# First feed-forward tile's gate and up groups set behind the last attention slot, with a new memory layout for the second part

**Trace summary.** How to read it: one execution, slowest core, us unless ns; L and a number is a source line. 1 busy time by engine, 2 the same in 40 slices (tenths; PEclk the granted TensorE clock), 3 DMA queues, 4 the chain that set the end, 5 groups by cost and what they waited for, 6 DMA issues and landing times.

```text
span 2768.8 us, 75681 instructions; the slowest of 8 cores (2742.8 to 2768.8 us)
## 1 busy us (share of the span) xinstructions
PE 2517.9 (91%) x29254; PEld 1442.6 (52%) x29254; DVE 1698.4 (61%) x2962; ACT 1175.9 (42%) x1669; POOL 747.6 (27%) x791
## 2 busy tenths in 40 slices
PE   5899999888998998896549999999999999999998
PEld 3566666666666666664424444444444444444443
DVE  2477777777777778877735555455455455455553
ACT  3666666665666666564312222222222222222221
POOL 3455655554565555555200000000000000000000
PEclk8999999999999999998679999999999999999999
DMA  9444455445545544543632213212212212212212
GB/s 181 123 135 126 119 151 154 126 117 162 145 127 144 141 126 136 164 136 107 218 106 61 65 39 69 65 39 69 65 39 69 65 39 69 65 39 69 65 39 54
DMA packets 320684, 278.69 MB, mean 101 GB/s; under 512 B 260944, under 2 KB 273360, under 8 KB 319696
## 3 DMA queue, kind: packets, MB, share of 16 engines
q1 hardware_dynamic: 316448, 258.06, 34.1%
q0 software_dynamic: 3888, 15.80, 3.4%
HBM read 180.54 MB, written 46.14 MB: 82 GB/s over the span
## 4 chain that ended last, share of the span: by engine, by line
PE 81%; DVE 7%; issue 6%; DMA 2%; POOL 2%; ACT 1%; DVEq 0%; SPq 0%; POOLq 0%; ACTq 0%
PE Fp L1078 16%; PE Fp L1058 16%; PE Fp L1065 16%; PE Gp L772 6%; PE Fp L927 5%; PE Gp L892 4%; PE Gp L802 4%; PE Gp L789 3%; PE Fp L935 2%; PE Gp L844 2%; DVE x1t L1252 1%; PE Fp L965 1%; DMA wblk<-w 1%; PE Fp L949 1%; PE Fp L954 1%
## 5 line engine op out<-in xcount | busy, mean ns | idle before, releaser
L1615 ACT ACTIVATE sil<-Fp,xsc 128x512 f32<-128x512 f32 x256 | 175.8, 687 | 868.9 <-PE Fp L1058 868.9
L1058 PE MATMUL Fp<-wg,xqfm 128*128 128x512 fp8e4 x2048 | 485.5, 380 | 26.4 <-DMA xqfm<-xq 25.4
L1065 PE MATMUL Fp<-wu,xqfm 128*128 128x512 fp8e4 x2048 | 483.9, 379 | 0.0
L1078 PE MATMUL Fp<-wd,hqfm 128*128 128x512 fp8e4 x2048 | 450.1, 381 | 3.5 <-DMA hqfm<-hq 3.5
L1369 DVE SCALAR_TENSOR_TENSOR h<-Fp,xsc,sil 128x512 f32<-128x512 f32 x256 | 191.9, 750 | 309.7 <-PE Fp L1065 291.9
L753 POOL TENSOR_TENSOR lnv<-lnv,mhalf 128x1 f32<-128x1 f32 x32 | 17.6, 551 | 1344.4 <-DVE lnv L1409 1344.4
L1058 PEld LDWEIGHTS Fp<-wg,xqfm 128*128 128x128 bf16 x2048 | 200.6, 98 | 269.4 <-issue 29.0
L1078 PEld LDWEIGHTS Fp<-wd,hqfm 128*128 128x128 bf16 x2048 | 201.0, 98 | 247.5 <-issue 7.8
L1065 PEld LDWEIGHTS Fp<-wu,xqfm 128*128 128x128 bf16 x2048 | 200.4, 98 | 242.1 <-issue 0.8
L772 PE MATMUL Gp<-xfm,wqkvT 128*128 128x256 bf16 x2048 | 250.6, 276 | 14.6 <-DVE wqkvT L1102 12.0
L772 PEld LDWEIGHTS Gp<-xfm,wqkvT 128*128 128x128 bf16 x2048 | 192.7, 99 | 44.2 <-issue 16.1
(11 more groups left out here) (170 smaller groups left out, 3831.6 us busy)
## 6 DMA issues: line engine op xcount, KB each, us to landing
wblk<-w SPq DMA_DIRECT2D x192, 512.0 KB, 5.5
x1t<-x SPq DMA_DIRECT2D x32, 512.0 KB, 6.2
x1s<-x1t SPq DMA_DIRECT2D x32, 512.0 KB, 3.8
x1g<-x1s SPq DMA_DIRECT2D x32, 512.0 KB, 3.5
out<-ot SPq DMA_DIRECT2D x32, 512.0 KB, 2.6
w8s<-w8o SPq DMA_DIRECT2D x96, 128.0 KB, 5.3
xfm<-xT POOLq DMA_DIRECT2D x15, 512.0 KB, 5.8
wg<-w8s SPq DMA_DIRECT2D x8, 512.0 KB, 10.7
```

The lines of the kernel that those rows point to most:

```text
L1058: r = e.matmul(psg, lhsT=xqfm[:, xb + ic * 128: xb + (ic + 1) * 128], rhs=wg8[:, ic * INNER + cc * 512: ic * INNER + (cc + 1) * 512], star ...
L1065: r = e.matmul(psu, lhsT=xqfm[:, xb + ic * 128: xb + (ic + 1) * 128], rhs=wu8[:, ic * INNER + cc * 512: ic * INNER + (cc + 1) * 512], star ...
L1078: r = e.matmul(psolA if oc == 0 else psolB, lhsT=hqfm[:, kk * 128:(kk + 1) * 128], rhs=wd8[:, kk * 1024 + oc * 512: kk * 1024 + (oc + 1) * ...
L1615: e.activation(out=sil[:, (cc % 2) * 512:(cc % 2) * 512 + 512], in_=psg, func=AF.Silu, scale=xsc[:, 4 + 2 * (t % 2):5 + 2 * (t % 2)]).then ...
```

**Old kernel.**

| | before |
|---|---|
| median of 3 runs | 2782.71 us (2772.87 to 2814.32) |
| profiled execution, its time | 2770.34 us |
| its span, slowest core | 2768.8 us (cores 2742.8 to 2768.8) |
| busy: PE, DVE, ACT, POOL | 91%, 61%, 42%, 27% |
| chain that ended last: PE, DVE, issue, DMA | 81%, 7%, 6%, 2% |
| L1058 gate and L1065 up matmuls, 128x512 | 2048 each, mean 380 and 379 ns |
| L1078 down matmuls | 2048, mean 381 ns |
| L892 output projection matmuls | 512, mean 399 ns |

**Task.**

```python
x = _layernorm(x + attention(x))          # short conv, silu, delta rule, gated norm, W_out
x = _layernorm(x + ffn(x))

def _weight_quant(w):
    scale = 1.0 / jnp.clip(jnp.mean(jnp.abs(w)), 1e-05)
    return jnp.clip(jnp.round(w * scale), -1.0, 1.0) / scale
def _act_quant(x):                        # one scale per token
    scale = 127.0 / jnp.clip(jnp.max(jnp.abs(x), axis=-1, keepdims=True), 1e-05)
    return jnp.clip(jnp.round(x * scale), -128.0, 127.0) / scale
def _bitlinear(x, w):
    return jnp.einsum('bsi,oi->bso', _act_quant(x), _weight_quant(w))
def ffn(x):                               # w_gate, w_up: 4096x1024, w_down: 1024x4096
    gate = jax.nn.silu(_bitlinear(x, w_gate))
    return _bitlinear(gate * _bitlinear(x, w_up), w_down)
# attention, per token and head (16 heads of 64):
#   S = S * exp(g);  delta = (v - S k) * beta;  S = S + k delta;  o = S q
#   h = o * silu(z);  h = h * rsqrt(mean(h*h) + eps) * norm_weight;  out = h @ W_out.T
```

**Change tried.** The layout of the second part is ordered anew, with unused blocks as spacers, so that what the first feed-forward tile needs lies over memory that is free earlier. The reload and the codes of tile 0 move into the last full slot (31). VectorE and ScalarE leave their slots 32 and 33, and what these held is put among the groups of feed-forward tile 0; on TensorE the output projection of the last tile follows its fifth gate and up pair.

```diff
@@ memory of the second part
     wg8 = sB("wg8", [128, 8 * INNER], F8)
     wu8 = sB("wu8", [128, 8 * INNER], F8)
-    wd8 = sB("wd8", [128, 32 * D], F8)
-    x1g = [sB("x1g%d" % i, [128, 1024], F32) for i in range(3)]
+    hq = sB("hq", [128, 4096], BF16)
+    hqfm = sB("hqfm", [128, 4096], BF16)
+    sB("over_small_consts", [128, 1572], BF16)
+    x1g = [sB("x1g%d" % i, [128, 1024], F32) for i in range(2)]
...
+    sB("over_qkvs_even", [128, 1000], BF16)
+    ot = [sB("ot%d" % i, [128, 1024], F32) for i in range(2)]
+    x1g.append(sB("x1g2", [128, 1024], F32))
+    sB("over_gates_and_masks", [128, 9216], BF16)
+    h2 = sB("h2", [128, 4096], F32)
+    sB("over_vtm_to_hn", [128, 9824], BF16)
+    wd8 = sB("wd8", [128, 32 * D], F8)
@@ sync_slot
+        if t == NTT - 1:
+            e.wait_ge(s_mu, NTT - 2)
+            e.wait_ge(s_halo, 4 * NTT)
+            for i in range(2):
+                e.wait_ge(s_x1s[i], 16 * (NTT // 2 - 1))
+                sync_x1g(e, i)
         sync_w(e, t, 1)
...
         sync_w(e, t, 5)
+        if t in (NTT - 1, NTT):
+            sync_xt(e, t - NTT + 1)
@@ sync_ffn
         e.wait_ge(s_x1s[1], 16 * (NTT // 2))
-        sync_x1g(e, 0)
         wait_codes_stored(e, 2)
         e.dma_start(out=wd8[:], in_=w8_d[2]).then_inc(s_w8l[2], 16)
-        sync_xt(e, 0)
...
-            if t + 1 < NTT:
+            if 2 <= t + 1 < NTT:
                 sync_x1g(e, t + 1)
...
-            if t + 1 < NTT:
+            if 2 <= t + 1 < NTT:
                 sync_xt(e, t + 1)
@@ pe_slot (the same for oc2 = 1)
-        u_OUT(e, t - 1, 0)
+        if t < NTT:
+            u_OUT(e, t - 1, 0)
@@ pe_gu
-        if n >= 2:
+        if n == 0:
+            e.wait_ge(s_t1, NTT)
+        elif n == 1:
+            e.wait_ge(s_o, NTT)
+        else:
             e.wait_ge(s_sil, n - 1)
@@ pe_ffn
                 pe_gu(e, t, cc)
+                if t == 0 and cc == 4:
+                    u_OUT(e, NTT - 1, 0)
+                    u_OUT(e, NTT - 1, 1)
@@ v_slot
         v_QK(e, t + 1, 0)
+        if t == NTT - 1:
+            v_xmax(e, 0)
         v_round(e, t, 6, 0)
         v_QK(e, t + 1, 1)
         v_round(e, t, 6, 1)
+        if t == NTT - 1:
+            v_xcodes(e, 0)
@@ v_phase1, and s_phase1 alike
-        for t in range(T0, TN):
+        for t in range(T0, NTT):
@@ v_xquant is split in two
+    def v_xquant(e, t):
+        v_xmax(e, t)      # the row maximum and the scales
+        v_xcodes(e, t)    # the codes, in two operations
@@ v_ffn
+    def v_last(e, cc):
+        p = NTT - 1
+        if cc == 0:
+            v_meansq(e, p)
+        if cc == 1:
+            v_hn(e, p)
+        if cc == 4:
+            for oc2 in range(2):
+                v_OUT(e, p, oc2)
+                v_bn(e, p, oc2)
+            v_stats(e, p)
+
     def v_ffn(e):
-        v_xquant(e, 0)
         for t in range(NTT):
             for cc in range(8):
                 v_h(e, t, cc)
+                if t == 0:
+                    v_last(e, cc)
@@ s_ffn, behind the silu of group n
+                if n == 0:
+                    a_ln(e, NTT - 2)
+                    a_sq(e, NTT - 1)
+                if n == 1:
+                    for i in range(6):
+                        a_w(e, NTT, i)
+                if n == 6:
+                    a_ln(e, NTT - 1)
```

More of the change, by code:

```diff
@@ L261, in build_nc @@
     sil = sB("sil", [128, 2 * 512], F32)
-    h2 = sB("h2", [128, 4096], F32)
     hmx = sB("hmx", [128, 8], F32)
-    hq = sB("hq", [128, 4096], BF16)
-    hqfm = sB("hqfm", [128, 4096], BF16)
     xsc = sB("xsc", [128, 8], F32)
     hsc = sB("hsc", [128, 8], F32)
-    ot = [sB("ot%d" % i, [128, 1024], F32) for i in range(2)]
     bst = sB("bst", [128, 12], F32)
     lnv = sB("lnv", [128, 8], F32)
+    sB("over_qkvs_even", [128, 1000], BF16)
[5 more added lines that the diff above has]
+    wd8 = sB("wd8", [128, 32 * D], F8)
     esB.close()
@@ L1037, in pe_slot @@
         pe_PS(e, t, 1)
-        u_OUT(e, t - 1, 1)
+        if t < NTT:
+            u_OUT(e, t - 1, 1)
         pe_KU(e, t, 1)
@@ L1340, in v_phase1, with v_xmax @@
                 v_wout(e)
-    def v_xquant(e, t):
-        src = x1g[t % 3]
+    def v_xmax(e, t):
         e.wait_ge(s_x1[t % 3], 16 * (t // 3 + 1))
@@ L1347, in v_xquant @@
         e.drain()
-        e.tensor_reduce(out=xsc[:, 0:1], in_=src[:], axis=AX.X, op=ALU.max, apply_absolute_value=True)
+        e.tensor_reduce(out=xsc[:, 0:1], in_=x1g[t % 3][:], axis=AX.X, op=ALU.max, apply_absolute_value=True)
         e.drain()
@@ L1355, in v_xquant, with v_xcodes @@
         e.drain()
-        e.tensor_scalar(out=xqy[:], in0=src[:], scalar1=xsc[:, 2:3], scalar2=MAGIC, op0=ALU.mult,
+    def v_xcodes(e, t):
+        e.tensor_scalar(out=xqy[:], in0=x1g[t % 3][:], scalar1=xsc[:, 2:3], scalar2=MAGIC, op0=ALU.mult,
                         op1=ALU.add).then_inc(s_xqy, 1)
```

**After the run.** The kernel now needs 1.6% less time.

| | before | after |
|---|---|---|
| median | 2798.52 us (4 runs, 2772.87 to 2911.99) | 2734.86 us (4 runs, 2730.85 to 2742.78) |
| profiled execution, span of the slowest core | 2768.8 us | 2729.1 us |
| spans of the cores, mean | 2759.6 us | 2719.2 us |

The ratio of after to before is 0.984 (0.981 to 0.987), so the kernel became 1.6% faster. It is taken from undisturbed runs alone, as are the mean spans given further down, which is why it is nearer to 1 than the ratio of the medians. In a second comparison of the same two kernels it was 0.986 (0.984 to 0.988), 2733.01 us against 2776.78 us.

A forecast was written before the change was run, and what follows sets the result against it. The hand-over was taken as bound by its chain of waits, the other 31 tiles by TensorE at 1.73 us a group. Net 45.0 - 4 - 4 - 2 = 35 to 38 us saved, giving 2742 us, range 2725 to 2762.

The forecast's parts named there:

- 45.0 us removed: Hand-over from attention to feed-forward: the 45.0 us from last attention sum to first gate group, TensorE almost idle, disappear.
- The projection costs about 4 us among full-speed groups: First feed-forward tile: the last output projection gives back about 4 us; five gate and up pairs, about 19 us, cover its input.
- The codes cost up to 4.0 us in slot 31: Last attention slot: making the first tile's activation codes there gives back up to 4.0 us on VectorE, which is on the chain.
- side estimate: First feed-forward tile: five of eight gate and up pairs, 1.73 us a group and a cold first of 3.57, last about 19 us.
- The up codes might limit the start: Start of the first tile: the last up-code load lands at 1373 to 1380 us, a little later with a store wait; 1 us allowed.
- Late input for the third tile: Third feed-forward tile: its input may come late and cost another 1 us.
- The down codes, the other load named: Down-code load: waits for the last store, must land before the second tile's groups end, some 28 us later; took under 18 us.
- The rival with no gain at all: Mixed tile: in-order engines stall on each other and TensorE's clock stays at half, giving back all 37 us: 2780 us; no separate chance.

**Why the kernel became faster, and where the prediction was right and wrong.**

The prediction was 2742 us, 2725 to 2762, within 2% of before. Measured were 2734.86 us and a ratio of 0.984 (0.981 to 0.987), inside the range, and faster by a little more than forecast. The saving forecast was 45.0 - 4 - 4 - 2, that is 35 us, or up to 38 if the allowances were not used up; the mean span of the eight cores fell by 42.7 us, from 2762.9 to 2720.1. Of the 7.7 us between 35 and 42.7, about 3 are the cost of the codes in the slot that they moved to, which was set too high; about 2 are the first pair of groups and 1.8 the cold start (both from core 7), which were not in the sum; and 1.2 are a shorter rest, whose cause is open. The time of 2742 us also starts from 2777 to 2780 us and not from the median of 2782.71 that was known.

The main cause is the idle time of TensorE at the hand-over from attention to feed-forward. Before, 45.0 us passed on core 7 between the start of the last attention sum and the first gate group, with one 5.4 us group of matmuls in them; now the first gate group starts 3.5 us ahead of that sum (2.8 on the mean of the cores). Up to tile 2's first gate group the hand-over fell from 115.6 to 73.1 us on the mean of the cores. With the norm and the projection of the last tile put ahead of the groups again, and the early codes kept, it took 90.2 us and the kernel 2750.48 us: about 25 us of the gain come from making tile 0's codes a slot earlier, about 16 from running its groups beside the norm chain. With the new memory layout alone the kernel took 2775.97 us against 2776.78, so the gain is not the layout's.

Step by step:

- **45.0 us removed, since tile 0's codes don't hang on the last tile's norm.** Right: the idle time was gone in every profile of the changed kernel, and with only the projection put ahead again the hand-over stayed 25.4 us shorter than before.
- **The projection costs about 4 us among full-speed groups, and its input is ready after five pairs.** Right: 3.46 us, with no idle time before it on any core.
- **The codes cost up to 4.0 us in slot 31, where VectorE is on the chain.** This term was mis-sized. The slot grew by 1.0 us on the mean, and was only 0.2 us longer than in the kernel with the new layout alone. VectorE is indeed on the chain: three more reductions, 3.5 us of work, made the slot 2.9 us longer. But the 3.9 us of codes (1411.72 to 1415.67 in the old place) lengthened the slot's first part, up to where ScalarE copies P, by only 2.0 us. VectorE's busy time there rose by 2.5 us on core 7, as a weight operation of 0.7 us moved out of it, and 0.5 us of that filled a wait. The part behind ran 1.1 us shorter on the mean; on core 7 it had a granted clock of 0.82 instead of 0.58.
- **What was not in the sum.** The prediction let the groups start about with the last sum and took nothing for it. The first pair ran 3.5 us ahead of the sum on core 7, as its two PSUM banks are free once VectorE has read them for the product that is added in that sum, and the second pair then waited 1.4 us. And tile 0 no longer starts cold: 1.78 us on core 7. The prediction used the cold first group of 3.57 us in a side estimate, but did not credit its end.
- **The up codes might limit the start, 1 us allowed.** They did not show up as the releaser. Their last load was issued at 1371.8 us and landed at most 10.8 us later, 1382.6, ahead of the first gate group at 1383.37. But on five of the eight cores the groups waited for tile 0's transposing load, which stands behind them in the same queue, 0.5 to 2.6 us. Its issuing took 5.0 to 7.3 us on the eight cores, and that of tile 2's 1.2 us on core 4, so the loads ahead of it may have acted through it; no run tested that.
- **Late input for the third tile, 1 us allowed.** Right in kind. Tile 2's reload stood in the queue behind four transposing loads whose issuing took 13.6 us behind the 4 MB load of the down codes. VectorE waited 5.2 us for it, TensorE 2.6 us on core 4, and its next group ran cold, 3.57 us instead of 1.89. With the reload ahead of that load the gap was gone on all eight cores. Five of those eight then took 71.6 us from the last sum to tile 2, and the changed kernel took 73.1 and 74.9 on the mean of its two profiles, so late input of every kind cost about 1.5 and 3.3 us against the 2 us allowed. The down codes, the other load named, were in time: they landed at 1429.29 on core 7, 16 us ahead of the first down projection.
- **The rival with no gain at all, stalls and a half clock for the whole mixed tile.** It did not come: the granted clock was 1.00 over both tile 0's and tile 1's groups on core 7. In the second profile one core had its first pair slow, 2.1 and 3.1 us instead of 1.7 each, and no more.

The Trainium skill's page "TensorE: Matmul & The Clock Gate", section "Wait — 56ns, not 53.3ns?", gives the start-to-start time of matmuls of 512 columns as 426.7 ns cold and 215.7 ns warm. The trace agrees: eight warm gate matmuls take 1.727 us from start to start, 216 ns each, and on core 4 the eight behind the gap took 3.36, 420 ns each, 2% under the page's cold figure. The Trainium skill's page "DMA: Bandwidth & Descriptors", section "Queues, rings and completion order", says that each engine consumes the descriptors of its ring in the order of the ring. The run with the reload moved ahead of the 4 MB load does not contradict that, but what held the reload back was its issue: on core 4 it was issued at 1426.63, when the four transposing loads had been issued and the 4 MB load had landed (1423.92). The wait of up to 5.2 us went with the order alone.

**What to carry to other kernels.**

At the border of two phases, ask of each input of the next phase which tile it truly needs; if the first tile of the next phase depends on a tile finished long ago, its preparation can move into the last slot and its matmuls can cover the tail chain of the last tile. Price work that is put on a chain engine by the idle time it finds there and by what the later start does to the part behind it, not by its length alone, and test it by adding more of the same. When large loads move with the border, reload the small things that the next tiles wait for ahead of them in the same queue.

**What the runs showed of the hardware.**

- In the first part of slot 31 on core 7, mostly small matmuls, TensorE was 63% busy over 20.8 us before and 58% busy over 22.7 us after, and had a granted clock of 0.59 both times. With the codes in it, the 8 matmuls of the slot's second projection group took 1.9 us instead of 3.6 on core 7. With the layout alone, they took 1.9 us on three of the four cores whose first part was over 22 us long and 2.9 on the fourth, and 3.6 on the four with a first part of 20.8 us. In the kernel before, with 20.7 to 20.8 us on seven cores, they took 3.6 on three and 1.9 to 3.4 on four. So a longer first part went with an earlier full clock, though not strictly. What makes it rise there was not tried.
- The gap in tile 1 had different lengths on the cores of the two profiles of the changed kernel and of the one with three more reductions. Behind each of those from 0.2 to 2.0 us the next group went on at full clock (1.73 us to the next start, or less). Behind 2.14, 2.47, 2.54, 2.60, 2.74, 2.75, 3.29 and 4.49 us it took 2.9 to 3.4 us, so the gap of 2.60 us cost 4.2 in all. The length alone does not decide: ahead of tile 0's first group, in the changed kernel, gaps of 2.56 and 2.58 us were followed by groups at full clock.
- Tile 0's four transposing loads took 5.3 to 5.4 us to issue in the kernel before, where the 4 MB load had landed, and 10.6 to 13.6 us in the changed kernel's two profiles, where it had been issued 2.4 to 5.0 us ahead of them. What the same queue was to issue next waited as long.
